# Moving three of the sixteen output-projection weight loads behind head 14's query and key transposes

### What does this kernel compute?

```python
x = x + layernorm(attn(layernorm(x)))
x = x + layernorm(ffn(layernorm(x)))

# attn: q, k, v = split(x @ w_qkv); q, k = layernorm(rope(q)), layernorm(rope(k)), per head
a = tril(einsum('bhnd,bhmd->bhnm', q, k) ** 4)
out = einsum('bhnm,bhmd->bhnd', a / sum(a, -1), v) @ w_out
# ffn: bw = sign(weight) * mean(abs(weight), -1); out = x @ bw.T + bias
```

### What was edited?

The requests for planes 8, 9 and 10 leave steps 9, 10 and 11 of pass 15. They are now issued behind the pass, ahead of planes 11 to 15, and behind the same wait for the key transpose of head 14. Planes 0 to 7 stay where they were. Arithmetic, buffers and all other transfers are the same.

```diff
@@ steps()
-            if p == H - 1 and 1 <= m <= 11:
+            if p == H - 1 and 1 <= m <= 8:
                 yield ("wout", m - 1, 0, 0)
...
         if p == H - 1:
-            for m in range(11, MC):
+            for m in range(8, MC):
                 yield ("wout", m, 0, 0)
@@ gpsimd_program()
                 elif kind == "wout":
                     w.wait_ge(pq, 240 + h + 1)
-                    if h >= 11:
+                    if h >= 8:
                         w.wait_ge(d_qk[1], 240)
                     g.dma_start(out=LNXT[:, h * E:(h + 1) * E],
                                 in_=wout[h * 128:(h + 1) * 128, :]).then_inc(d_wo, 16)
```

### What does the profiler show before the change?

The page is one execution under the profiler, slowest core; times in us unless marked ns, Lnnn a source line. Parts: engine busy times, 40 slices in busy tenths (PEclk is TensorE's granted clock), DMA queues, the critical chain, the costliest instruction groups (busy, mean ns, idle before and its releaser), DMA issues.

```text
span 1507.1 us, 31652 instructions; the slowest of 8 cores (1502.9 to 1507.1 us)
## 1 busy us (share of the span) xinstructions
PE 1408.6 (93%) x9256; PEld 809.4 (54%) x9256; DVE 1166.1 (77%) x3180; ACT 787.7 (52%) x1642; POOL 194.6 (13%) x390
## 2 busy tenths in 40 slices
PE   2898999999999999999999999767999999999996
PEld 1555666666666666666666666444444444444442
DVE  4968888887888888888888878755577777777777
ACT  3951777777777767777777777676000101001001
POOL 1110121110211111211111103211100000000000
PEclk9999999999999999999999999879999999999998
DMA  9752352443533624615524447946833343342222
GB/s 252 267 92 55 58 98 58 85 77 72 92 61 69 112 51 71 115 41 85 98 59 85 77 68 123 145 76 156 275 109 98 112 132 93 114 137 85 98 57 84
DMA packets 181734, 154.14 MB, mean 102 GB/s; under 512 B 164384, under 2 KB 164384, under 8 KB 173376
## 3 DMA queue, kind: packets, MB, share of 16 engines
q0 software_dynamic: 15840, 89.73, 26.0%
q1 hardware_dynamic: 165728, 62.40, 19.2%
HBM read 132.19 MB, written 29.36 MB: 107 GB/s over the span
## 4 chain that ended last, share of the span: by engine, by line
PE 57%; DVE 25%; issue 8%; DMA 5%; ACT 2%; SPq 1%; DVEq 1%; POOL 0%; ACTq 0%; POOLq 0%
PE P L408 23%; PE P L501 13%; PE P L515 12%; PE P L460 4%; PE P L443 4%; DVE QN L642 3%; DVE T L550 2%; DVE T L547 2%; DVE QST L574 2%; DVE QR L561 2%; DMA AFM<-xb 2%; DMA KFM<-QN 2%; DVE OUTH L673 2%; DVE XST L593 2%; DMA L2F<-LN2C 1%
## 5 line engine op out<-in xcount | busy, mean ns | idle before, releaser
L408 PE MATMUL P<-WH,LNXT 128*128 128x384 bf16 x4096 | 757.9, 326 | 23.9 <-ACT VPAD L776 11.1
L408 PEld LDWEIGHTS P<-WH,LNXT 128*128 128x128 bf16 x4096 | 394.4, 98 | 287.1 <-issue 40.9
L812 ACT ACTIVATE XB<-P 128x512 bf16<-128x512 f32 (+3 forms) x640 | 329.8, 521 | 13.8 <-PE P L443 11.7
L817 ACT ACTIVATE S4B<-XB 128x512 bf16<-128x512 bf16 (+3 forms) x379 | 219.5, 579 | 54.6 <-ACT XB L812 1.3
L443 PE MATMUL P<-QFM,KFM 128*128 128x512 bf16 (+3 forms) x640 | 224.7, 356 | 8.0 <-DVE KFM L654 3.8
L515 PE MATMUL P<-SW,L2F 128*128 128x512 fp8e4 x1024 | 223.3, 379 | 1.2 <-DMA L2F<-LN2C 1.2
L501 PE MATMUL P<-LNXT,WH 128*128 128x512 bf16 x1024 | 223.3, 379 | 0.1
L869 POOL TENSOR_TENSOR S4B<-S4B,TRI 128x128 bf16<-128x128 bf16 x160 | 76.9, 482 | 703.9 <-ACT S4B L817 701.2
L515 PEld LDWEIGHTS P<-SW,L2F 128*128 128x128 bf16 x1024 | 100.2, 98 | 122.2 <-issue 1.7
L501 PEld LDWEIGHTS P<-LNXT,WH 128*128 128x128 bf16 x1024 | 100.0, 98 | 120.9 <-issue 0.2
L547 DVE TENSOR_TENSOR T<-P,CS 128x256 f32<-128x256 f32 x256 | 106.5, 416 | 62.7 <-PE P L408 62.4
(11 more groups left out here) (101 smaller groups left out, 1103.0 us busy)
## 6 DMA issues: line engine op xcount, KB each, us to landing
WH<-wqkv POOLq DMA_DIRECT2D x16, 1536.0 KB, 14.8
X<-xb POOLq DMA_DIRECT2D x9, 1024.0 KB, 5.4
out<-X POOLq DMA_DIRECT2D x9, 1024.0 KB, 4.5
XB<-fwt POOLq DMA_DIRECT2D x16, 512.0 KB, 8.4
LNXT<-wout POOLq DMA_DIRECT2D x16, 512.0 KB, 13.3
attn_sc<-AFM SPq DMA_DIRECT2D x15, 512.0 KB, 17.1
XB<-xb SPq DMA_DIRECT2D x7, 1024.0 KB, 7.3
WH<-attn_sc POOLq DMA_DIRECT2D x13, 512.0 KB, 6.0
```

What stands on the lines that cost most here:

```text
L408: mm = t.matmul(PQ[m % 2][:, 0:384], LNXT[:, m * E + kc * 128:m * E + (kc + 1) * 128], WH[par][:, kc * 384:(kc + 1) * 384], start=(kc == 0 ...
L812: s.activation(S2B[u % 4][:, 0:nj], PS[u % 4][:, 0:nj], ACTF.Square).then_inc(s2, 1)
L817: s.activation(S4B[u % 8][:, 0:nj], S2B[u % 4][:, 0:nj], ACTF.Square).then_inc(s4, 1)
```

### What were the times without the change?

| what | value |
|---|---|
| time, median of 3 runs | 1512.87 us (1512.81 to 1514.31) |
| profiled execution | 1508.59 us |
| span of its slowest core (core 7) | 1507.1 us |
| spans of the 8 cores | 1502.9 to 1507.1 us |
| TensorE busy | 1408.6 us (93%) |
| VectorE busy | 1166.1 us (77%) |
| ScalarE busy | 787.7 us (52%) |
| `LNXT<-wout` requests | 16 of 512 KB, median 13.3 us to landing |

### What was predicted before the run?

The path at the end of pass 15 was taken to run through head 14's two transposes; the slowest core gains some 3.5 us, the metric 3.2: 1512.87 - 3.2 = 1509.7 us, range 1507.6 to 1512.6 us.

### What happened to the run time?

The edit hardly moved the run time (-0.21%).

The changed kernel takes 1509.44 us (median of 13 runs) beside 1513.41 us for the kernel before (median of 13 runs). The ratio is 0.9979 with a 95% interval of 0.9971 to 0.9987, that is 3.2 us less (2.0 to 4.4). The profiled execution took 1508.69 us and its slowest core's span is 1507.2 us.

What follows compares the result with a forecast made beforehand.

Steps and rivals of the forecast that it cites:

- The chain carries it on: End of pass 15: head 15's statistics, normalization and turning and head 14's scores are chained to the gain on VectorE.
- The transposes fall to the median of other heads: Head 14, pass 15: transposes take about their median, query 3.4 us less; 3.97 us VectorE idle shrinks to a few tenths.
- The late requests are hidden: GpSimd behind pass 15: eight requests instead of five, 1.6 us more ahead of head 14's first masks, most of it hidden.
- The side named for a slower outcome: Eight queued planes delay masks and head 13's spill, clock stays down in passes 16, 17: about 1516 us; slower chance 0.08.
- The metric gains less than the slowest core: Whole kernel: slowest core gains some 3.5 us, metric 3.2 us, since core 0 already ends at 1503.7 against core 7's 1507.1.

### Why was the prediction right?

Forecast were 1509.7 us against 1512.87 us, a gain of 3.2 us, in a range of 1507.6 to 1512.6 us. Measured were 1509.44 us and a ratio of 0.9979 (0.9971 to 0.9987), also 3.2 us. The mechanism was right in its main line, with one step missed (the key transpose); that the two gains agree to a tenth is in part luck, as the last point below shows.

**Main cause.** At the end of pass 15 everything waits for head 14's query and key transposes, and in the kernel before these shared the DMA engines with the last of weight planes 8 to 10. The change takes that traffic away. VectorE's wait for the two fell from 3.97 to 0.30 us on core 7 and from 2.0 to 0.4 us in the mean of the cores, and pass 15 became 3.7 us shorter on core 7 and 1.7 us in the mean. Three runs show that it is this traffic. Without planes 8 to 10 altogether the ratio to the kernel before was 0.9983, as good as the change itself. With the three planes requested early again and a second time late, the waits were back to 2.2 us in the mean and the ratio was 1.0006. With six planes requested ahead of the landing of the two transposes (8 to 13) instead of three, the waits were 10.1 to 22.6 us and the ratio 1.012, 18.1 us more.

**The chain carries it on.** The forecast said that what follows is chained to the gain instruction. On core 7 the way from the start of pass 16 to stage B is 79.3 us in both kernels, so nothing was given back there. In the mean of the cores it is 80.3 us before and 80.8 us after, a difference well inside the spread from core to core.

**The transposes fall to the median of other heads.** This held for the query (5.47 to 1.85 us, forecast about 2.05) and failed for the key. It was forecast at about 2.37 us and took 3.78 us, more than the 3.21 us of before. The step had also read 4.45 us as head 14's, which was the maximum over five heads and belonged to head 13, whose transposes ran before any plane was requested. The error did little harm. The key transpose starts when the query's has left the queue, and that is what came 3.6 us sooner; from request to landing the key took 5.9 us before and 5.8 us after. What VectorE waits for, the landings of both, came 6.1 and 5.8 us after the requests, where heads 10 to 12 of the kernel before needed 4.5 to 4.8 us: the pair did not come down to the usual time. What is left of the wait, 0.4 to 0.6 us by core with planes 8 to 10 not loaded at all, is also there for head 13 of the kernel before (0.6 us on core 7), so these planes do not cause it; what does stays open.

**The late requests are hidden.** Forecast were 1.6 us more of requests on GpSimd, mostly hidden. The block took 4.30 us instead of 2.71, and the first mask ended some 0.2 us ahead of the write that the same product waits for. TensorE's wait ahead of that product was 2.64 us, against 2.73 us before. That was the edge: with all 16 requests in the block, 8.71 us, TensorE waited 7.26 us for a mask and the ratio was 1.0027. The side named for a slower outcome is real in its masks, then, and lies at more planes than were moved; its part in the clock was not tested. The planes requested late landed by 1000 us, some 48 us ahead of the output projection, as forecast.

**The metric gains less than the slowest core.** The forecast took 3.5 us for core 7, the slowest, and made it 3.2 us because core 0 was already at 1503.7 us. Cores that had waited 0.8 us did win only some tenths (core 0: pass 15 from 59.6 to 59.2 us). But no core stays the slowest. Over the 23 runs of the kernel before that the ratios of the experiments rest on, seven of the eight cores were the slowest at least once, core 7 in two of them. And core 3 went from fastest to slowest, 1502.9 to 1507.2 us, with a shorter pass 15 and a stage B that was 4.3 us longer, part of it at a lower granted clock. The run without planes 8 to 10, made on the same chip as those 23, suggests what the metric follows: averaged over the runs that its ratio rests on, the mean of the eight cores was 1503.4 us against 1505.4, and the slowest core 1506.7 us against 1509.1. So 2.0 us won by the mean core became 2.4 us of the slowest, not core 7's 3.7 us. No runs of the changed kernel are on record beside these; its interval of 2.0 to 4.4 us holds 2.4 us as well as 3.7. The forecast of 3.2 us started from one core's wait in one execution, so its closeness says little of this step.

### What carries over to other kernels?

A transfer that nobody waits for soon should not be in flight when one lands that everybody waits for: look at the DMA share just ahead of the critical transfer, and move only as many requests as empty it. Requests moved behind the critical transfer stand ahead of other work on the engine that issues them; eight fitted into an existing wait here, sixteen did not. When the gain is as small as the scatter of a core's span, measure it in the stretch where it acts and with many runs.

### What did the runs show of the hardware that was not expected?

- The price of traffic beside a DMA transpose grows much faster than the traffic. With planes 8 to 10 requested ahead, the pair took 8.7 us on core 7, and 5.6 us with them gone. With planes 8 to 12 ahead and plane 13 requested beside it, it took 19.9 us on core 7 and 28.1 us on the slowest core, of which the key transpose was 17.3 us. There the DMA share stayed over 1 from 956 to 980 us while the rate fell from 176 to 64 GB/s.
- The first of the two transposes took the delay. Before, it ran until 962.1 us beside planes 9 and 10, of which the last landed at 962.3 us, and the key transpose behind it took 3.21 us. With the planes gone the first was 3.6 us shorter and the second 0.6 us longer on its queue, though not from request to landing (5.9 and 5.8 us).
- In the run with six planes beside the transposes TensorE's granted clock was 0.77 in the stretch in which it fell idle and 0.50, the 1.2 GHz level, in the next 8 us with no matmul. The Trainium skill, "TensorE: Matmul & The Clock Gate", section "What's actually happening", says that the throttled clock is the default and activity releases it; these rows agree.
- Head 13's spill transpose took 11.5 us on core 7 before the change and 21.9 us after it (16.9 and 26.0 us to landing), beside eight planes instead of five. Nothing waited for it, so this cost no time there.
